# One of six edge groups' MLP computed in layer 0, another one in layer 1, and read back in layer 2

## The diff under test

Group 1's MLP is computed in layer 0 and group 4's in layer 1, for the same iteration number; layer 2 computes the other four. In layers 0 and 1 the first product stands in slot 3 (`EARLY_A`), the difference on VectorE in slot 4, the three z in slot 5, in banks 3, 2 and 0 of `ps_edge`. VectorE copies them out in slot 0 of the next iteration, ScalarE's queue stores them to DRAM in slot 1, and layer 2 reads them into SBUF with the raw attributes. Slot 5 has no matmuls on zeros, the other slots keep theirs; these now wait until z has left bank 3, and the first radial product waits until all three have been copied. In layer 2 slots 1 and 4 have no product and no z; `ve_msg` reads z of these groups from SBUF. The first product of the next group that is kept is computed in the slot of the one before.

```diff
+EARLY = (1, 4)
+KEPT = (0, 2, 3, 5)
+NZ = len(KEPT)
+KEPT_FROM = [sum(GROUPS[k][1] for k in KEPT[:j]) for j in range(NZ)]
+ZT = sum(GROUPS[k][1] for k in KEPT)
+EARLY_A, EARLY_LO, EARLY_Z = 3, 4, 5
+EARLY_BANK = (3, 2, 0)
...
+        zg_dram = nc.dram_tensor("zg", [NI, len(EARLY), P, 3 * D], F32, kind="Internal").ap()
...
+        early_split = also("early_split", [P, 2, 2, MW])
+        early_hi, early_lo = early_split[:, 0, :, :], early_split[:, 1, :, :]
+        early_sb = also("early_sb", [P, 2 * MB * MW])
         r3 = sb("r3_sb", [P, 2, MB * MW])
+        early_full = early_sb[:, 2 * MW:4 * MW].rearrange("p (c n) -> p c n", c=2)
+        early_raw = early_sb[:, 4 * MW:5 * MW]
+        zg = early_sb[:, 2 * MW:2 * MW + 6 * D].rearrange("p (b t d) -> p b t d", b=2, t=3)
+        zg_stage = sb("zg_stage", [P, 3, D])
...
+        def next_kept(i, k):
+
+            j = KEPT.index(k) + 1
+            return (i + 1, KEPT[0]) if j == NZ else (i, KEPT[j])
...
+            t0, n = GROUPS[EARLY[l]]
+
+            sp.wait_ge(early_a, it * 2 + 2)
+            pass_waits(sp)
+            for half in range(2):
+                sp.dma_start(early_raw[half * C:(half + 1) * C, 0:n * P],
+                             io["raw"][bass.ds(i, 1), :, t0 * P:(t0 + n) * P].rearrange("a p n -> p (a n)")).then_inc(early_raw_in, 16)
             if more:
...
+        def sp_zg(sp, i, j):
+
+            sp.wait_ge(zg_read, i * 2 + j + 1)
+            pass_waits(sp)
+            sp.dma_start(zg[:, j, :, :], zg_dram[bass.ds(i, 1), j, :, :].rearrange("a p (t d) -> (a p) t d", d=D)).then_inc(zg_in[j], 16)
 
         def sp_edges_2(sp, it, i, left):
 
 
             if left:
                 sp_indices(sp, 1, i + 1, it + 1)
-            sp_raw(sp, i + 1, range(3))
+            sp_raw(sp, i + 1, KEPT[0:2] if left else KEPT[0:1])
+            if left:
+                sp_zg(sp, i + 1, 0)
             if left > 1:
                 sp_indices(sp, 0, i + 2, it + 2)
             if left:
-                sp_raw(sp, i + 1, range(3, NG))
+                sp_raw(sp, i + 1, KEPT[2:])
+                sp_zg(sp, i + 1, 1)
...
+                pe.wait_ge(early_z_read, (layer_its[l][0] + i) * 3 + 3)
...
+        def z_products(pe, z, hi, lo):
+
+            pe.matmul(z, rounded(ones[:, :]), rounded(bc3[:, :]), start=True, stop=False)
+            for c in range(2):
+                pe.matmul(z, rounded(hi[:, c, :]), rounded(wc_hi[:, c, :]), start=False, stop=False)
+                pe.matmul(z, rounded(hi[:, c, :]), rounded(wc_lo[:, c, :]), start=False, stop=False)
+                mm = pe.matmul(z, rounded(lo[:, c, :]), rounded(wc_hi[:, c, :]), start=False, stop=(c == 1))
+            return mm
+
         def pe_z(pe, i, k):
 
 
-            t0, n = GROUPS[k]
-            pe.wait_ge(r_lo_done, i * NG + k + 1 + 2)
-            for t in range(t0, t0 + n):
-
-                pe.wait_ge(z_read, i * TPI + last_use(t, 2, TPI) + 1 + TPI)
-                z = ps_z[:, t % 2, :]
-                pe.matmul(z, rounded(ones[:, :]), rounded(bc3[:, :]), start=True, stop=False)
-                cols = slice((t - t0) * P, (t - t0 + 1) * P)
-                for c in range(2):
-                    pe.matmul(z, rounded(r_hi[:, k % 2, c, cols]), rounded(wc_hi[:, c, :]), start=False, stop=False)
-                    pe.matmul(z, rounded(r_hi[:, k % 2, c, cols]), rounded(wc_lo[:, c, :]), start=False, stop=False)
-                    mm = pe.matmul(z, rounded(r_lo[:, k % 2, c, cols]), rounded(wc_hi[:, c, :]), start=False, stop=(c == 1))
-                mm.then_inc(z_done, 1)
+            j = KEPT.index(k)
+            pe.wait_ge(r_lo_done, i * NZ + j + 1 + 2)
+            for t in range(GROUPS[k][1]):
+                q = KEPT_FROM[j] + t
+
+                pe.wait_ge(z_read, i * ZT + last_use(q, 2, ZT) + 1 + ZT)
+                cols = slice(t * P, (t + 1) * P)
+                z_products(pe, ps_z[:, q % 2, :], r_hi[:, j % 2, :, cols], r_lo[:, j % 2, :, cols]).then_inc(z_done, 1)
+
+        def pe_early_a(pe, l, it):
+
+
+            n = GROUPS[EARLY[l]][1]
+            m = MLP_IN[l][-1]
+            pe.wait_ge(early_raw_in, it * 32 + 32)
+            pe.wait_ge(mlp_act[2], mlp_number(l, it - layer_its[l][0], m) + 1 + 2)
+            pe.wait_ge(early_z_read, it * 3 + 3)
+            for c in range(2):
+                half = slice(c * C, (c + 1) * C)
+                pe.matmul(ps_edge[:, c, 0:n * P], we1[half, c * P:(c + 1) * P], early_raw[half, 0:n * P],
+                          start=True, stop=True).then_inc(early_a, 1)
+
+        def pe_early_z(pe, it):
+
+            pe.wait_ge(early_lo_done, it + 1)
+            for t in range(3):
+                cols = slice(t * P, (t + 1) * P)
+                z_products(pe, ps_edge[:, EARLY_BANK[t], 0:D], early_hi[:, :, cols], early_lo[:, :, cols]).then_inc(early_z, 1)
...
+                if l < 2 and k == EARLY_A:
+                    pe_early_a(pe, l, it)
+                if l < 2 and k == EARLY_Z:
+                    pe_early_z(pe, it)
+                if l == 2 and k in KEPT:
+                    pe_a(pe, *next_kept(i, k))
                     pe_z(pe, i, k)
...
-                    pe_keep_warm(pe, WARM[l])
+                    if k != EARLY_Z:
+                        pe_keep_warm(pe, WARM[l], it)
                     pe_sum(pe, l, it, k, 0, 1)
...
+        def pe_keep_warm(pe, n, it):
+
+            pe.wait_ge(early_z_read, it * 3 + 1)
...
+        def ve_early_lo(ve, it):
+
+            ve.wait_ge(early_r, it * 2 + 2 + 1)
+            ve.tensor_tensor(rounded(early_lo[:, :, :]), early_full[:, :, :], early_hi[:, :, :], ALU.subtract).then_inc(early_lo_done, 1)
+
+        def ve_early_out(ve, it):
+
+
+            ve.wait_ge(zg_out, it * 16 + 16)
+            for t in range(3):
+                ve.wait_ge(early_z, it * 3 + t + 1 + 1)
+                pass_waits(ve)
+                ve.tensor_copy(zg_stage[:, t, :], ps_edge[:, EARLY_BANK[t], 0:D]).then_inc(early_z_read, 1)
...
+            early = k in EARLY
+            if early:
+                ve.wait_ge(zg_in[EARLY.index(k)], i * 16 + 16)
+            for t in range(n):
+                if early:
+                    z, read = zg[:, EARLY.index(k), t, :], zg_read
+                else:
+                    q = KEPT_FROM[KEPT.index(k)] + t
+                    ve.wait_ge(z_done, i * ZT + q + 1 + ZT)
+                    z, read = ps_z[:, q % 2, :], z_read
+                ins = ve.scalar_tensor_tensor(out=rows[:, t0 + t, :], in0=z, scalar=ew[:, bass.ds(i * TPI + t0 + t, 1)],
+                                              in1=rows[:, t0 + t, :], op0=ALU.mult, op1=ALU.add)
+                if not early or t == n - 1:
+                    ins.then_inc(read, 1)
...
-                    ve_r_lo(ve, *ahead(i, k + 1))
+                    if k in KEPT:
+                        ve_r_lo(ve, *next_kept(i, k))
                 if l < 3 and k + 2 < NG:
                     ve_hot(ve, l, it, k + 2, 0, 1)
                 if k == 0 and l < 3:
                     starts = load_starts(ve, i, NG)
                 for m in MLP_REST_AT[l][k]:
                     ve_r3_lo(ve, l, i, m)
+                if l < 2 and k == EARLY_LO:
+                    ve_early_lo(ve, it)
+                if l < 2 and k == 0 and not first:
+                    ve_early_out(ve, it - 1)
...
+        def act_early_r(act, l, it):
+
+
+            n = GROUPS[EARLY[l]][1]
+            act.wait_ge(early_z, it * 3 + 1)
+            for c in range(2):
+                act.wait_ge(early_a, it * 2 + c + 1 + 2)
+                relu_twice(act, c, n, early_hi[:, c, 0:n * P], early_full[:, c, 0:n * P]).then_inc(early_r, 1)
+
+        def act_zg_out(act, l, it):
+
+            act.wait_ge(early_z_read, it * 3 + 3 + 3)
+            act.dma_start(zg_dram[bass.ds(it - layer_its[l][0], 1), l, :, :].rearrange("a p (t d) -> (a p) t d", d=D),
+                          zg_stage[:, :, :]).then_inc(zg_out, 16)
...
+                if l < 2 and k == EARLY_A:
+                    act_early_r(act, l, it)
+                if l < 2 and k == 1 and not first:
+                    act_zg_out(act, l, it - 1)
+                if l == 2 and k in KEPT:
+                    act_relu_a(act, *next_kept(i, k))
```

More of the change, by code:

```diff
@@ L118, in build @@
         hot = sb("hot", [P, TPI, WIN])
-        ARENA = max(RING * 3 * 8 * C + RING * 3 * 4 * WIN, 15 * MW)
+        ARENA = max(RING * 3 * 8 * C + RING * 3 * 4 * WIN, 16 * MW)
         split = also("split", [P, ARENA])
         arena = sb("arena", [P, ARENA])
[L126 to L129, removed]
+        raw = arena[:, 0:NZ * MW].rearrange("p (b n) -> p b n", b=NZ)
+        r_full = arena[:, 4 * MW:8 * MW].rearrange("p (b c n) -> p b c n", b=2, c=2)
+        r_hi = split[:, 8 * MW:12 * MW].rearrange("p (b c n) -> p b c n", b=2, c=2)
+        r_lo = split[:, 12 * MW:16 * MW].rearrange("p (b c n) -> p b c n", b=2, c=2)
         u_ring = arena[:, 0:RING * 3 * 8 * C].rearrange("p (t j c) -> p t j c", t=RING * 3, j=8)
```

(91 more changed lines are left out.)

23 lines of the change are left out of this document (10 added, 13 removed).

## The program it belongs to

```python
def _layernorm(x, axis=-1, eps=1e-05): ...
# layer 0 (_L0_gnn_ref), h = relu(layernorm(x)) ahead of every layer
    neighbor_emb = segment_sum(edge_val[:, None] * h[edge_src], edge_dst)
    out = (h @ W1.T + b1) + (neighbor_emb + neighbor_emb * h) @ W2.T + b2
    # leaky relu, rows normalised, added to x
# layer 1 (_L1_gnn_ref)
    relu(h @ W1.T + segment_sum((h @ W2.T)[src], dst))
# layer 2 (_L2_gnn_ref): the edge MLP is on raw edge attributes alone
    polarity = jnp.clip(edge_attr[:, 0:1], 0.0, 1.0)
    raw = edge_attr[:, 1:]
    e = jax.nn.relu(raw @ W_e1.T + b_e1) @ W_e2.T + b_e2
    gated = e * (polarity + 0.01)
    edge_emb = gated @ W_le.T + b_le
    msg = jax.nn.relu(x[src] + edge_emb)
    aggr = jax.ops.segment_sum(msg, dst, num_segments=x.shape[0])
    h = (x + aggr) @ W_g1.T + b_g1        # layernorm, relu, W_g2
# layer 3 (_L3_gnn_ref): radial MLP on edge_rbf, tensor product of gathered rows, segment sums
    r = silu(silu(silu(edge_rbf @ M1) @ M2) @ M3); tpw = (r @ M4).reshape(-1, 4, C)
```

## Where the time went without the edit

| quantity | value |
|---|---|
| time, median of 3 runs | 5080.38 us (5077.16 to 5084.38) |
| profiled execution, its own time | 5080.03 us |
| span of the profile | 5078.2 us |
| busy: TensorE, VectorE, ScalarE, GpSimd | 88%, 53%, 43%, 63% |
| mean granted TensorE clock (share of full) | 0.874 |
| gathers (L505), 3332 | 962 ns each |
| message adds of layer 2 (L1000), 833 on VectorE | 483 ns each |
| message relus of layer 2 (L1365), 294 on ScalarE | 810 ns each |
| matmuls on zeros (L773), 1764 | 442 ns each |

### One profiled run, no edit

The page is one execution under the profiler, slowest core; times in us unless marked ns, Lnnn a source line. Parts: engine busy times, 40 slices in busy tenths (PEclk is TensorE's granted clock), DMA queues, the critical chain, the costliest instruction groups (busy, mean ns, idle before and its releaser), DMA issues.

```text
span 5078.2 us, 115847 instructions
## 1 busy us (share of the span) xinstructions
PE 4459.0 (88%) x30257; PEld 2852.5 (56%) x30257; DVE 2712.5 (53%) x7659; ACT 2158.7 (43%) x4605; POOL 3208.0 (63%) x3346
## 2 busy tenths in 40 slices
PE   2898999997999989989999999999987888888883
PEld 1344444443444444447777777777766666666662
DVE  5233333332222222225666666666657888888886
ACT  2354545443444444436666666666651111111110
POOL 0777777775777777766555555555537766666661
PEclk6788888887888888879999999999988888888886
DMA  5454445544555555554444444444435555555552
GB/s 193 131 145 142 143 143 143 144 143 121 164 165 164 165 165 164 164 147 136 122 121 124 124 121 125 122 122 124 123 95 151 149 149 154 146 150 152 149 150 76
DMA packets 470943, 715.29 MB, mean 141 GB/s; under 512 B 154099, under 2 KB 363636, under 8 KB 470772
## 3 DMA queue, kind: packets, MB, share of 16 engines
q0 software_dynamic: 159936, 436.95, 30.4%
q1 hardware_dynamic: 185300, 142.92, 10.0%
q10 hardware_dynamic: 125664, 134.92, 8.3%
HBM read 598.82 MB, written 115.61 MB: 141 GB/s over the span
## 4 chain that ended last, share of the span: by engine, by line
PE 53%; issue 13%; POOL 9%; DVE 9%; DMA 9%; DVEq 2%; ACT 1%; SPq 1%; ACTq 0%; POOLq 0%
POOL rows L505 9%; PE ps_fold L596 6%; PE ps_sum L575 6%; PE ps_edge L620 5%; DMA rows<-table,idx 5%; PE ps_edge L630 4%; PE ps_edge L773 4%; PE ps_edge L647 3%; PE ps_edge L646 3%; PE ps_edge L642 3%; PE ps_edge L645 3%; DMA arena<-in_rbf 3%; PE ps_node L521 2%; PE ps_sum L584 2%; PE ps_node L522 2%
## 5 line engine op out<-in xcount | busy, mean ns | idle before, releaser
L505 POOL DMA_INDIRECT rows<-table,idx x3332 | 3205.7, 962 | 1685.4 <-issue 1016.3
L1345 ACT COPY parts<-ps_sum 96x256 f32<-96x256 f32 (+1 forms) x1176 | 427.3, 363 | 1820.9 <-PE ps_sum L584 969.5
L596 PEld LDWEIGHTS ps_fold<-stacked,parts 96*128 96x128 f32 (+1 forms) x4704 | 675.0, 206 | 467.3 <-issue 374.5
L596 PE MATMUL ps_fold<-stacked,parts 96*128 96x32 f32 (+1 forms) x4704 | 757.1, 286 | 145.3 <-DVE acc L978 120.8
L978 DVE TENSOR_TENSOR acc<-acc,ps_fold 128x64 f32 x1176 | 257.8, 219 | 856.8 <-PE ps_fold L596 768.4
L575 PE MATMUL ps_sum<-rows,hot 128*32 128x256 f32 x4998 | 611.9, 427 | 40.3 <-DMA rows<-table,idx 39.2
L1000 DVE SCALAR_TENSOR_TENSOR rows<-ps_edge,ew,rows 128x256 f32<-128x256 f32 x833 | 398.4, 483 | 431.1 <-PE ps_edge L647 401.2
L620 PE MATMUL ps_edge<-arena,m_sums 128*128 128x384 f32 (+1 forms) x882 | 494.3, 677 | 121.8 <-DMA arena<-in_rbf 121.5
L773 PE MATMUL ps_edge<-zeros,ident 128*128 128x512 bf16 x1764 | 575.5, 442 | 0.0
L647 PE MATMUL ps_edge<-wc_hi,split 128*128 128x256 f32 x1666 | 467.1, 280 | 0.0
L646 PE MATMUL ps_edge<-wc_lo,split 128*128 128x256 f32 x1666 | 466.9, 280 | 0.0
(11 more groups left out here) (186 smaller groups left out, 6715.3 us busy)
## 6 DMA issues: line engine op xcount, KB each, us to landing
r<-arena ACTq DMA_DIRECT2D x294, 192.0 KB
r_sb<-r SPq DMA_DIRECT2D x294, 192.0 KB
rows<-table,idx POOLq DMA_INDIRECT x3332
arena<-in_raw SPq DMA_DIRECT2D x496, 96.0 KB, 2.8
h_t_in<-h_t ACTq DMA_DIRECT2D x196, 128.0 KB
h_t<-h_new_t ACTq DMA_DIRECT2D x147, 128.0 KB
table<-t_out ACTq DMA_DIRECT2D x98, 128.0 KB
arena<-in_rbf SPq DMA_DIRECT2D x147, 48.0 KB
```

What stands on the lines that cost most here:

```text
L505: pool.indirect_dma_start(rows[:, t, :], None, table[l], bass.IndirectOffsetOnAxis(ap=idx[:, t:t + 1], axis=0)).then_inc(rows_in[k], 16)
L596: mm = pe.matmul(ps_acc[:, c, :], parts[0:n * WIN, k % 2, c * P:(c + 1) * P], stacked[0:n * WIN, :], start=True, stop=True, skip_group_che ...
L1345: act.copy(parts[0:n * WIN, k % 2, :], ps_parts[0:n * WIN, :]).then_inc(parts_out, 1)
```

## Timing with the edit

New time over old: 0.9866, so faster.

The changed kernel takes 5007.59 us, the median of four runs (5005.11 to 5020.83), against 5078.77 us: a ratio of 0.9866, 95% interval 0.9844 to 0.9887. It is 71 us faster; 210 us were forecast. The profiled execution is the slowest of the four, with a span of 5018.9 us, and its layer 0 is longer than in every later run that left that layer alone (1116.0 us from first to last gather, against 1097.9 to 1114.2).

The account below looks back on a forecast made before the run. GpSimd's gathers were to bound layers 0 and 1, TensorE layer 2. 5080 - 274 (layer 2) + 59 (new waits in layers 0 and 1) = 4865; predicted 4870 us, 8 times in 10 between 4780 and 5010.

Parts of the forecast that it names:

- 24.9 were forecast: Layer 2's period per iteration after the change, in us, down from 30.5, saving 5.6 x 49 = 274 us.
- the 1.5 of the sum: Layer 2, emptied slots 1 and 4: waiting that takes 23.4 us to 24.9 us, estimated at 0.8 us each.
- 29 were allowed: Layer 0: time lost to new waits, in us, from 0.6 us per iteration; the same for layer 1.
- what is removed, and at what price: Layer 2's TensorE loses two groups of 3.54 us per iteration: 30.5 - 2 x 3.54 = 23.4 us left.
- the size of the waits in the emptied slots: Layer 2, slots 1 and 4: 0.8 us each, as VectorE's add and ScalarE's relu take 0.48 and 0.81 us.
- the slower case: Clock 0.84 in all layers: layers 0 and 1 at 23.2 us, layer 2 at 27.9; about 5120 us, slower 0.07.
- layers 0 and 1 take the work in: Most of 3.54 us more TensorE work each fits under the gathers with more clock; new waits cost 0.6 x 98 = 59 us.
- The way named as the strongest to a slower kernel: Clock stays 0.84 in layers 0 and 1 (167 us more), falls to it in layer 2 (saves only 127); slower 0.07.

## Looking back

### Why the forecast was too large

The kernel got 71 us faster, not 210. The time, 5007.6 us, lies just inside the stated range (4780 to 5010), which it owes to the width of the range. The main cause is layer 2: it went from 30.4 to 27.3 us per iteration, where 24.9 were forecast, and 2.4 us times 49 iterations are 118 us of the missing 139. In the two slots whose product and z were taken out, TensorE waits 2.45 us per iteration in place of the 1.5 of the sum (47 us), and because of these waits it runs part of the time at its lower clock (69 us). The rest is in layer 0, which lost 71 us in the profiled execution, where 29 were allowed.

- **Right: what is removed, and at what price.** Two groups of three tiles at 3.54 us of TensorE each were to leave 23.4 us. A group that is kept still takes 3.54 us, and in six kernels with waits of 1.8 to 3.0 us per iteration, 23.4 us plus the waits is the length of an iteration at full clock within 0.1 us.
- **Wrong: the size of the waits in the emptied slots.** The forecast put 0.8 us into each (1.5 in the sum), for the message add and its relu ahead of the sum. Measured are 1.27 and 1.18 us, and for another reason: in an emptied slot two folds (the matmuls that bring a group's sums together) follow each other with 1.1 to 1.3 us of work from the start of one to the end of what stands between. The second needs VectorE's add of the first, which stands behind the message adds, the difference of the edge MLP (0.95 us for three tiles) and, in slot 0, 1.2 us of register loads. With the add moved ahead of the difference and the loads put into another slot, the waits for it were gone, the period fell to 25.9 us and the kernel took 4947.2 us. Behind the add stands a second releaser, a copy on ScalarE behind the message relu: in that kernel folds still waited 0.76 us in the mean (71.0 us over 93), now for that copy. The term is 2.45 us instead of 1.5: 0.95 x 49 = 47 us.
- **Wrong: no term for the clock in layer 2.** The forecast had it only in the slower case, as an all-or-nothing fall to 0.84. Two waits of 1.2 us per iteration were enough for a part of it: granted 0.94, some iterations at 25.9 us and others at 28.7. With 0.86 us of matmuls on zeros put into each wait, and the folds going no sooner, the clock was 1.00, the mean period 25.9 instead of 27.3 us, and the kernel took 4938.8 us: 1.4 x 49 = 69 us. The clock came up to 0.98 without filler as well, when the waits were cut from 2.45 to 1.9 us, so it is not that TensorE has less work. Whether the sum of the waits or the length of the single one decides was not tried. The Trainium skill, in "TensorE: Matmul & The Clock Gate" under "What's actually happening", says that the low clock is the default and that activity releases it; the trace agrees (0.94 to 1.00 by filler that computes nothing).
- **Half right: layers 0 and 1 take the work in.** The expectation was that a TensorE that waits less is granted more clock, that the gathers on GpSimd still set the period, and that 0.6 us per iteration are lost. The clock rose from 0.84 and 0.82 to 0.89 and 0.90. In layer 1 the gathers do still follow each other at 0.3 us, and only 0.4 us per iteration were lost, most of it because a gather took 975 ns in place of 955; what made them longer stays open. Layer 0 lost 71 us, 1.45 us per iteration, and there the gathers no longer set the period: in 980 us they waited 76.0 us for sums on TensorE, up to 2.9 us at a time, where it had been 9.4 us, at most 0.3. Two things were shown to matter, each worth about 30 us of the kernel where it was taken away alone. One is the copies of z out of PSUM, which stood behind one-hot matrices and register loads on VectorE (moved ahead: the layer's gathers 1116 to 1077 us, the kernel 4977.2 us). The other is the store of z to DRAM (two thirds of z's traffic left out: 1079 us, the kernel 4979.3 us). The store stands ahead of the load of `h_t` on the same DMA queue, and VectorE's wait for that load fell from 39.9 to 14.3 us; that it acts in this way is argued, as the wait stayed at 36.3 us when the copies were moved. Either way layer 0 stays some 25 us above the 1053 us of the kernel before. Whether the two add up was not tried, and how either turns into clock (0.96 and 0.92 in place of 0.89) stays open.
- **Not it: the traffic itself on the gathers.** With two thirds of z's traffic left out, layer 2 kept its 27.3 us, and a gather took 0.972 us in place of 0.974; in layers 0 and 1 it took 0.977 and 0.971 us in place of 0.974 and 0.975.

The way named as the strongest to a slower kernel (0.84 in layers 0, 1 and 2) did not come.

What stays open is the layer with all waits gone: each edit that took one releaser away brought out the next (VectorE's add, ScalarE's copy, ScalarE's block of nodes), and the shortest period reached was 25.7 us.

### What to carry to other kernels

When work is taken out of one slot of a software pipeline, list everything that the slot's remaining instructions wait for, and place each releaser by its whole queue, loads of registers included: the work that goes was hiding that queue. Price a short wait of TensorE twice, once as its length and once as the clock that it may cost afterwards, and look at single iterations: here two lengths that alternate were the sign. An edit that removes the releaser that the view of waits names may show only the next one; a filler of known length inside the wait tells the clock's part without touching any order.

### What the runs showed of the hardware

Loading six registers from SBUF on VectorE takes about 1.2 us of its queue and hides behind a running instruction: with a difference of 0.95 us in front the add came 0.4 us after the one-hot matrix, with one of 0.18 us it came 1.18 us after. The Trainium skill, in "Runtime: NRT & Kernel Launch" under "Instruction fetch mechanics", gives about 200 ns per register for register loads, an estimate of 1.2 us for six. The trace does not bear out a price per register: of the two loads, both from SBUF, the one of four registers took 0.35 us and the one of two 0.52 us, and the rest of the 1.2 us is register operations around them.

A store of 384 KB ahead of a load of 128 KB on one queue showed as a wait for the load: 39.9 us over 980 us of layer 0 (36.3 to 46.9 in the other runs with that store), 14.3 us with a store of 128 KB, and 14.7 us with no store.
